# Routed expert layer of a two-block vision tower: units that span a head's experts, and first products in f32

## The diff under test

A unit is now two hidden numbers of all 64 experts of one head, so the softmax weights of a head, turned once with their 64 rows placed twice, stand right for all 16 units of that head; VectorE multiplies by them from SBUF, with a broadcast over units, and no product spreads them. The division by the softmax sum is moved behind the second products, into the multiply that makes `comb`. W1 is stored in SBUF as f32, one head of a half in each quarter of the partitions (16 rows and a row of biases), straight from DRAM; z is laid out the same way with a row of ones. First products are f32, K = 17 rows, the four heads in four row tiles. Twelve units make a fill of PSUM, in two uses of two banks; three such pairs rotate. A GELU takes 864 columns. All 128 units of hidden values are kept. W1's pack is no longer loaded ahead of the packs of the attention's sums and of the choice. GpSimd waits with the rounding of the last weights until the second block's normalisation is done, in pieces of a chunk each; two thirds of the sizes' measuring moves between the GELUs. Some filler products (`stay_warm`) around the stage are dropped or moved.

```diff
--- before.py
+++ after.py
...
-HU = UNITS // 2
-HELD = 96
-W1_COLS = M_ * H_ + S_ * M_ * H_ // (S_ * R_)
-EBLK = M_ // 32
+BIAS_ROW = R_
+ROWS1 = R_ + 1
...
-W_PARTS, Z_PARTS = (0, 1, 0, 1, 0, 2), (0, 0, 1, 1, 2, 0)
-PRODUCTS = len(W_PARTS)
-BIAS_ROW = R_ * PRODUCTS
-STACK = BIAS_ROW + 3
...
+FILLS = 6
+USES = 2 * FILLS
...
-    "choice": ("P", "C", "identb", "zsel"),
-    "experts": ("sel", "b2", "G1", "g1b", "G2", "g2b"),
+    "choice": ("P", "C", "identb"),
+    "experts": ("b2", "G1", "g1b", "G2", "g2b"),
...
-        w_stack = sb("w1_parts_by_row", [STACK, S_, M_ * H_], BF16)
-        w1_cut, w1_stacked = sem("w1_cut"), sem("w1_parts_stacked")
-        w1_parts_out = [sem(f"w1_part{n}_out") for n in range(3)]
-        scratch_w1 = nc.dram_tensor("scratch_w1", (3, S_ * R_, M_ * H_), BF16, kind="Internal").ap()
...
+        w1 = sb("w1_by_row", [128, HALVES, CH * 128])
+        loaded_w1 = sem("loaded_w1")
+        xnT1, ones_row = sb("xnT1_and_ones", [EC + 1, 2, NT]), sem("xnT1_ones_row")
+        zq = sb("z_by_head", [128, HALVES, ZW])
...
+        SEXT, HALF_COLUMNS = 6 * NT, HH * CH * NT
+        OPS = 2 * FILLS - 1
+        def places(k):
+            return [(c, j) for c in range(3 * k, min(3 * k + 3, CH)) for j in range(HH)]
+        def held_at(h, j, c):
+            k, slot = divmod(c, 3)
+            return h * HALF_COLUMNS + (2 * k * SEXT + j * NT if k == FILLS - 1 else
+                                       (2 * k + j // 2) * SEXT + (3 * (j % 2) + slot) * NT)
+        def product_at(h, j, c):
+            k, slot = divmod(c, 3)
+            use = USES * h + 2 * k
+            return 2 * (use % 3) + j if k == FILLS - 1 else 2 * ((use + j // 2) % 3) + j % 2, slot * NT
+        def shape_of(o):
+            h, r = divmod(o, OPS)
+            last = r == OPS - 1
+            bank = 2 * ((USES * h + r) % 3)
+            at = h * HALF_COLUMNS + r * SEXT
+            return h, r, bank, (at, 4 * NT, 4, NT) if last else (at, SEXT, 2, 3 * NT)
+        def ops_through(use):
+            h, r = divmod(use, USES)
+            return OPS * h + min(r, OPS - 1) + 1
...
-        def cut_weights(eng, ops, h):
...
+        WBANK = (6, 7, 6, 6)
+        SHARES_BANK = 6
...
-                def part_out(n):
...
+                for j in range(HH):
+                    sp.dma_start(w1[QUAD * j:QUAD * j + R_, :, :], ins["w1_rows"][j]).then_inc(loaded_w1, 16)
+                sp.dma_start(w1[R_:128:QUAD, :, :], ins["w1_bias"]).then_inc(loaded_w1, 16)
+                load(sp, "w2")
                 load(sp, "experts")
-                load(sp, "w2")
...
                 load(sp, "ffn")
                 load(sp, "attention1")
...
+                pe.wait_ge(ones_row, 1)
+                for h in range(HALVES):
+                    for a in range(2):
+                        last = nc.tensor.matmul(ps[:, 5 - h, 0:NT], held["P"][:, h, a, :], xnT1[:, a, :], start=a == 0,
+                                                stop=a == 1)
+                    last.then_inc(z_done, 1)
+                stay_warm(1, 7)
                 pe.wait_ge(z_padded, 1)
-                pe.wait_ge(z_ready, 1)
                 for h in range(HALVES):
-                    nc.tensor.matmul(ps[:, SBANK[h], 0:HALF], zT[:, 0:MAIN], held["C"][:, h * HALF:(h + 1) * HALF],
-                                     start=True, stop=True)
+                    pe.wait_ge(z_ready[h], 1)
+                    nc.tensor.matmul(ps[:, SBANK[h], 0:HALF], zq[:, h, 0:MAIN], held["C"][:, h, :], start=True, stop=True)
                     for j in range(HH):
-                        last = nc.tensor.matmul(ps[QUAD * j:QUAD * (j + 1), SBANK[h], HALF:HALF + M_], zT[:, MAIN:MAIN + QUAD],
-                                                held["C"][:, (HH * h + j) * M_:(HH * h + j + 1) * M_], start=True, stop=True)
+                        last = nc.tensor.matmul(ps[QUAD * j:QUAD * (j + 1), SBANK[h], HALF:HALF + M_], zq[:, h, MAIN:ZW],
+                                                held["C"][:, h, j * M_:(j + 1) * M_], start=True, stop=True)
                     last.then_inc(e_scored, 1)
-                def turn_weights(h):
...
+                def fill(f):
+                    if f >= 1:
+                        pe.wait_ge(gelu_done, ops_through(2 * f - 2))
+                    h, k = divmod(f, FILLS)
+                    for c, j in places(k):
+                        rows = slice(QUAD * j, QUAD * j + ROWS1)
+                        bank, at = product_at(h, j, c)
+                        last = nc.tensor.matmul(ps[:, bank, at:at + NT], w1[rows, h, c * 128:(c + 1) * 128],
+                                                zq[rows, h, 0:NT], start=True, stop=True)
+                    last.then_inc(h_done, 1)
+                def turn_weights(q):
+                    h, pair = divmod(q, 2)
+                    pe.wait_ge(weighed, h + 1)
+                    for jj in range(2):
+                        j, at = 2 * pair + jj, jj * NT
+                        for first, count, section, own in ((0, MAIN, j, 0), (MAIN, LEFT, HH, QUAD * j)):
+                            for rows in (slice(0, M_), slice(M_, 2 * M_)):
+                                last = nc.tensor.matmul(ps[rows, WBANK[q], at + first:at + first + count],
+                                                        ex[:, h, section, :], ident[:, own:own + count], start=True,
+                                                        stop=True)
+                    last.then_inc(w_turned, 1)
+                def turn_shares():
+                    pe.wait_ge(share_steps, 2)
+                    for h in range(HALVES):
+                        at = h * NT
+                        for first, count in ((0, MAIN), (MAIN, LEFT)):
+                            for j in range(HH):
+                                section, own = (j, 0) if first == 0 else (HH, QUAD * j)
+                                last = nc.tensor.matmul(
+                                    ps[QUAD * j:QUAD * (j + 1), SHARES_BANK, at + first:at + first + count],
+                                    total[:, h, section:section + 1].to_broadcast([128, QUAD]),
+                                    ident[:, own:own + count], start=True, stop=True)
+                    last.then_inc(s_turned, 1)
+                def biases(h):
+                    pe.wait_ge(wt_copied, 2 * h + 2)
+                    if h == 0:
+                        nc.tensor.matmul(ps[:, 7, 0:HALVES * NT], zeros[:, 0:128], zeros[:, 0:HALVES * NT], start=True,
+                                         stop=False, skip_group_check=True)
+                    for j in range(HH):
+                        nc.tensor.matmul(ps[QUAD * j:QUAD * j + R_, 7, h * NT:(h + 1) * NT],
+                                         held["b2"][:, HH * h + j, :], wt[0:M_, HH * h + j, :], start=False, stop=False,
+                                         skip_group_check=True)
+                def second(f):
+                    h, k = divmod(f, FILLS)
+                    pe.wait_ge(mult_done, ops_through(2 * f + 1))
+                    for c, j in places(k):
+                        u, at = (HH * h + j) * CH + c, held_at(h, j, c)
+                        last = nc.tensor.matmul(ps[QUAD * j:QUAD * j + R_, 7, h * NT:(h + 1) * NT],
+                                                held["W2"][:, u * R_:(u + 1) * R_], hidden[:, at:at + NT], start=False,
+                                                stop=c == CH - 1, skip_group_check=True)
+                    last.then_inc(y_done, 1)
+                pe.wait_ge(loaded_w1, 16 * (HH + 1))
+                fill(0)
+                stay_warm(8, 5)
+                turn_weights(0)
+                turn_weights(1)
                 await_pack(pe, "experts")
                 await_pack(pe, "w2")
-                pe.wait_ge(w1_stacked, 16 * (PRODUCTS + 1))
...
+                stay_warm(2, 5)
+                fill(1)
+                biases(0)
+                fill(2)
+                second(0)
+                fill(3)
+                turn_weights(2)
+                second(1)
+                fill(4)
+                pe.wait_ge(wt_copied, 3)
+                turn_weights(3)
+                second(2)
+                fill(5)
+                biases(1)
+                turn_shares()
+                second(3)
+                for f in range(FILLS, 2 * FILLS):
+                    fill(f)
+                    second(f - 2)
+                second(2 * FILLS - 2)
+                second(2 * FILLS - 1)
                 await_pack(pe, "ffn")
-                pe.wait_ge(w_measured, 2)
-                nc.tensor.matmul(ps[:, 5, 0:2], held["all_ones"][:, :], w_sums[:, :], start=True,
-                                 stop=True).then_inc(w_totalled, 1)
+                pe.wait_ge(w_measured, 3)
+                nc.tensor.matmul(ps[:, 6, 0:2], held["all_ones"][:, :], w_sums[:, 0:2], start=True, stop=False,
+                                 skip_group_check=True)
```

(144 more changed lines are left out.)

290 lines of the change are left out of this document (39 added, 251 removed).

## The computation

```
z = einsum('nd,sdr->nsr', x, P)              # 8 heads, 16 numbers each
scores = einsum('nsr,smr->nsm', z, C)        # 64 experts a head
topv, topi = top_k(scores, 4);  w = softmax(topv)
h = gelu(einsum('nsr,nskrh->nskh', z, W1[s, topi]) + b1[s, topi])    # 32 hidden numbers
comb = einsum('nskr,nsk->nsr', einsum('nskh,nskhr->nskr', h, W2[s, topi]) + b2[s, topi], w)
out = gelu(comb.reshape(n, 128) @ G1 + g1b) @ G2 + g2b
```

## Baseline

| | before |
|---|---|
| time, median of 3 runs | 152.78 us (152.15 to 154.9) |
| the profiled execution: span of its slowest core (core 3) | 153.6 us |
| spans of the 8 cores | 141.5 to 153.6 us |
| busy: TensorE, VectorE, ScalarE, GpSimd | 120.6, 79.4, 59.3, 40.6 us |
| DMA | 16.81 MB, of it 1.78 MB written |
| GELU of up to 432 columns (L1016) | 43 instructions, 524 ns each |
| first products (L812) | 128 instructions, 12.9 us busy |
| spreading the weights (L836) | 53 instructions, 13.0 us busy |
| second products (L854) | 256 records, 12.3 us busy |

### Its profile

One profiled execution on the slowest core, in us unless ns is written; L12 is line 12 of the kernel. 1 busy time (PEld: TensorE's weight loads), 2 busy tenths in 40 slices (PEclk: granted clock), 3 DMA queues, 4 the chain that ended last, 5 costly groups with the idle time before them and its releaser, 6 DMA issues.

```text
span 153.6 us, 3179 instructions; the slowest of 8 cores (141.5 to 153.6 us)
## 1 busy us (share of the span) xinstructions
PE 120.6 (79%) x1331; PEld 78.5 (51%) x1331; DVE 79.4 (52%) x196; ACT 59.3 (39%) x123; POOL 40.6 (26%) x48
## 2 busy tenths in 40 slices
PE   6669899169179999267988999998706998899962
PEld 2445797054169644155755667644305974554421
DVE  3005114335100257866547886884992247676792
ACT  3001205024000435862424775785500065365921
POOL 2000099992000001329400000003999300000300
PEclk9965999857965599975599999999995699999998
DMA  4999996999928989800000000000000000000000
GB/s 111 193 322 338 338 319 220 259 255 225 312 104 210 252 113 390 349 10 0 0 0 4 0 4 0 0 4 0 0 0 4 0 0 6 0 4 0 0 0 29
DMA packets 4507, 16.81 MB, mean 109 GB/s; under 512 B 1019, under 2 KB 1675, under 8 KB 3851
## 3 DMA queue, kind: packets, MB, share of 16 engines
q1 hardware_dynamic: 4494, 16.62, 37.7%
HBM read 14.84 MB, written 1.78 MB: 108 GB/s over the span
## 4 chain that ended last, share of the span: by engine, by line
PE 60%; DVE 16%; ACT 8%; issue 8%; DMA 5%; POOL 1%; SPq 1%; DVEq 0%; POOLq 0%
PE banks L836 7%; PE banks L854 7%; PE banks L582 6%; PE banks L812 6%; PE banks L710 6%; DMA x_and_tok_w<-in_emb_dram 5%; DVE ln_xn L116 5%; PE banks L739 4%; PE banks L902 4%; PE banks L677 3%; ACT L616 3%; PE banks L228 2%; PE banks L693 2%; PE banks L244 1%; PE banks L217 1%
## 5 line engine op out<-in xcount | busy, mean ns | idle before, releaser
L582 PE MATMUL banks<-zeros 128*128 128x512 bf16 x110 | 31.1, 419 | 5.3 <-issue 4.1
L1191 DVE TENSOR_TENSOR hidden<-hidden,banks 128x864 f32<-128x864 f32 (+1 forms) x22 | 22.5, 1027 | 8.4 <-PE banks L836 8.2
L1016 ACT ACTIVATE hidden<-banks 128x432 f32<-128x432 f32 (+1 forms) x43 | 20.2, 524 | 16.0 <-PE banks L812 16.0
L582 PEld LDWEIGHTS banks<-zeros 128*128 128x128 bf16 x110 | 10.8, 106 | 16.4 <-issue 7.0
L812 PE MATMUL banks<-z_parts_by_row,w_parts_by_row 99*128 99x144 bf16 x128 | 12.9, 240 | 4.0 <-ACT hidden L1016 2.3
L836 PE MATMUL banks<-weight_parts_by_row,pack_experts_b 96*128 96x432 bf16 (+2 forms) x53 | 13.0, 346 | 2.1 <-DVE weight_parts_by_row L1165 2.1
L812 PEld LDWEIGHTS banks<-z_parts_by_row,w_parts_by_row 99*128 99x128 bf16 x128 | 10.4, 105 | 7.5 <-issue 3.0
L854 PE MATMUL banks<-hidden,pack_w_f 128*16 128x144 f32 x256 | 12.3, 294 | 0.0
L616 ACT ACT_TABLE_LOAD x9 | 11.5, 1283 | 0.9 <-PEq L1572 0.7
L1379 POOL TENSOR_SCALAR pack_ffn_f<-pack_ffn_f,w_inverse 96x2048 f32<-96x2048 f32 (+1 forms) x2 | 2.9, 1435 | 31.4 <-DVE w_units L1203 31.4
L677 PE MATMUL banks<-x_and_tok_w 128*72 128x192 f32 x24 | 7.5, 485 | 3.0 <-DMA x_and_tok_w<-in_emb_dram 3.0
(11 more groups left out here) (187 smaller groups left out, 209.2 us busy)
## 6 DMA issues: line engine op xcount, KB each, us to landing
w_parts_by_row<-scratch_w SPq DMA_DIRECT2D x6, 512.0 KB
pack_ffn_f<-in_pack_ffn_f_dram SPq DMA_DIRECT2D x1, 1824.0 KB, 14.7
scratch_w<-w_part SPq DMA_DIRECT2D x3, 512.0 KB, 9.5
pack_attention_f<-in_pack_attention_f_dram SPq DMA_DIRECT2D x1, 1452.5 KB, 16.6
pack_sums_f<-in_pack_sums_f_dram SPq DMA_DIRECT2D x1, 1216.0 KB, 16.9
pack_w_f<-in_pack_w_f_dram SPq DMA_DIRECT2D x1, 1088.0 KB, 15.3
pack_w_f<-in_pack_w_f_dram SPq DMA_DIRECT2D x1, 1024.0 KB, 11.4
pack_qkv_f<-in_pack_qkv_f_dram SPq DMA_DIRECT2D x1, 978.0 KB, 11.1
```

Of the source, the lines that this page charges most:

```text
L582: nc.tensor.matmul(ps[:, bank, :], zeros[:, 0:128], zeros[:, :], start=True, stop=True)
L1016: nc.scalar.activation(hidden[:, at:at + width], ps[:, t % 3, 0:width], ACT.Gelu_apprx_tanh).then_inc(gelu_done, 1)
L1191: nc.vector.tensor_tensor(own, own, ps[:, pair_of_sextet(i):pair_of_sextet(i) + wide[0], 0:wide[1]], ALU.mult).then_inc(mult_done, 1)
```

## Timing with the edit

New time over old: 0.892, so faster.

| | before | after |
|---|---|---|
| time, median of 5 runs | 152.64 us (152.15 to 154.9) | 137.23 us (135.22 to 138.01) |
| the profiled execution: span of its slowest core | core 3: 153.6 us | core 6: 135.5 us (the execution took 137.23 us) |
| spans of the 8 cores | 141.5 to 153.6 us | 127.8 to 135.5 us |
| busy: TensorE, VectorE, ScalarE, GpSimd | 120.6, 79.4, 59.3, 40.6 us | 106.1, 67.7, 56.4, 25.2 us |
| DMA | 16.81 MB, 1.78 MB written | 11.44 MB, 0.11 MB written |

The ratio of the times is 0.892, with a 95% interval of 0.886 to 0.898. (Runs in which one die shows a lower clock than the other, the profiled one after the change among them, are left out of this ratio, so it lies under the quotient of the medians.)

A forecast was written before the change was run, and what follows sets the result against it. TensorE was taken to set the expert stage's pace from about 66 to 105 us. Savings of 11 (stage), 7 (rounding) and 3 us (loads), together 21, lead from 152.8 to 132 us, between 126 and 142.

The forecast's parts named there:

- 11 + 7 + 3 = 21: Whole kernel: 11 us from the expert stage, 7 from GpSimd's held-back rounding, 3 from W1's place in the load queue.
- The spreading product goes: Expert stage: 22 rounds of weight spreading at 0.47 us, 10.3 us, all on the chain, disappear.
- first products run on four row tiles: Expert stage: if row tiles overlap, twelve units' first products cost 0.92 us; without overlap the kernel might take about 158 us.
- A fill and a GELU stand in series: Expert stage: two PSUM rounds per fill leave these in series, 2.0 to 2.3 us a fill, 25 us for twelve.
- The gain was set at 11 us: Expert stage: expected to end 9 to 13 us earlier, taken as 11.
- the forecast had 4: Start of the expert stage: without cutting and sharing before it, the multiplies start some 4 us sooner than their 71.5 us.
- the pace of the old stage: Old experts, about 66 to 105 us: TensorE sets the pace, its products back to back at full granted clock.
- GpSimd's rounding: Behind the experts: holding it until normalisation is done frees a 5.35 us multiply, 5 us, plus about 2 us in later projections.
- the load term: Load queue at the front: W1 leaves it ahead of the attention's sums, whose 4.08 us wait should lose about 3 us.

## Afterwards

### Why the prediction was right, but for one term

**The outcome** of 137.2 us, 15.4 less than before, lies in the forecast of 132 us between 126 and 142. Its main cause is the expert stage, which takes 36.0 us from the normalisation to the combined experts instead of 49.5, on six of eight cores. The second cause is that GpSimd waits with its rounding and does it in pieces: with that alone put back the kernel took 144.0 us, 6.8 more. On the slowest cores of the two profiles the stage gave 11.0 us, the part behind it 6.8 and the part ahead of it 0.3, together 18.1 of their spans, where the sum had 11 + 7 + 3 = 21.

**The spreading product goes, and first products run on four row tiles.** The forecast counted 22 rounds of spreading at 0.47 us, 10.3 us; in the chain of the slowest core it had 7.4% of the span, 11.4 us, and it is gone. That this is most of the gain is read from the chain, for no run puts it back alone. The forecast was 0.92 us for a fill of PSUM with twelve units, if the tiles overlap; it takes 0.95 to 1.06 us. With all first products in one tile a fill took 3.13 us at the same clock, and the kernel 193.3 us in all, most of the stage at half the clock. The overlap is therefore what the f32 form stands on. The Trainium skill, TensorEngine Tiling (Array Packing), section Key Properties, says that different tiles can load weights and multiply in parallel; by these two numbers the trace agrees.

**A fill and a GELU stand in series.** The forecast was 2.0 to 2.3 us a round and 25 us for twelve. A round is 2.03 us where nothing else stands in it: 1.0 of TensorE, 0.90 of ScalarE and the handing over. It is 2.6 us where weights are turned or a measuring pass stands between the GELUs, and the eleven rounds from the second fill to the last GELU take 24.4 us on core 1. The GELU of 864 columns takes 886 ns and the multiply 1,051 ns, both as forecast. The gain was set at 11 us and is 13.5 on most cores. The term was too small at the start of the stage: the first multiply by the weights comes 9.6 us behind the normalisation in place of 16.0, 6.4 sooner where the forecast had 4. The forecast also took the pace of the old stage to be at full clock from 66 us on. Its first rounds were not: on the slowest core the clock was half from 67.0 to 77.2 us, and six first products took 0.72 us there instead of 0.38. On six cores the new stage has no such stretch.

**What the sum had no term for** is the clock. Behind each of the first two of ScalarE's three measuring passes between the GELUs TensorE is idle for 0.7 us. On two cores its clock fell from 2.4 to 1.2 GHz behind the first of them, and the stage took 38.5 us; with the loads of W1 held back the same happened on four cores. That gave back 2.5 of the 13.5 us on the slowest core, so that its 11.0 us meet the forecast of 11 is luck. With the passes behind the last GELU the rounds kept full clock and the stage took 34.5 us on all cores, but TensorE stood for the passes there, on four cores with the clock falling once more, and the time was 137.3 us, no better. That the idle stretch is what brings the clock down on some cores is not shown, for the others had the same stretch and kept it.

**GpSimd's rounding.** The forecast was 5 us for the normalising multiply that GpSimd held up and 2 for the clock behind it. From the combined experts to the result it is 39.1 instead of 45.9 us on the slowest core: the multiply takes 0.37 us instead of 5.35, and the projections behind it 3.2 instead of 5.4. The Trainium skill, SBUF — State Buffer, section Who interferes with whom, says of GpSimd and a VectorE instruction in a two-port mode that whoever issues first keeps the shared port pair for the whole instruction and the other blocks; the trace agrees, for a multiply that is 0.37 us by itself took 5.35 us beside a pass of 5.37 us that had begun 0.13 us ahead of it.

**The step that failed** is the load term: "W1 leaves the queue ahead of the attention's sums, whose wait of 4.08 us should lose about 3 us". That wait was not for the sums, which had landed some 15 us before it began. It ended 1.5 us after a packet of instructions had landed, and the stops of this kind on the other cores end 0.9 to 2.1 us after one, in every run; that TensorE waits for its instructions there is concluded from this and from the runs with the loads moved. The sums did land 1.7 us sooner, at 21.9 us, and nothing on the chain waited for them. Nor was W1 out of the way: it came close behind the sums, as four loads of 16 partitions each. Their 16 KB packets took 1.4 to 2.1 us on average, the load rate fell from 330 to about 140 GB/s, and the instruction packet that is due about then came only at 29.2 to 31.3 us. TensorE stopped there for 6.2 to 9.8 us, where it had been 2.0 to 4.9 us or nothing before; the second stop, the 4.08 us of the forecast, is 2.2 to 3.4 us now. So the front of the slowest core became 0.3 us shorter in place of 3, and that of the typical core 4.6 us longer. Three runs show that the stop hangs on W1's loads. With W1 loaded last, that stop was at most 4.3 us; with W1 held back, it was gone and the next one rose from 3 to 8 us; and with W1 spread over 128 partitions, twice the bytes with packets of the same length, packets took 0.8 us, the stop was at most 4.3 us, and the kernel took 132.3 us, 0.863 of before in place of 0.892. That this is the time forecast is chance in part, for other terms had missed too. The Trainium skill, SBUF — State Buffer, section Door 1: The DMA port swizzle, gives partitions 0 to 15 four of sixteen ports and 104 GB/s at 1 MiB; the trace's 128 to 152 GB/s, which has other loads in it, agrees in kind.

**What stays open:** how far ahead instructions are asked for, and what of the queue they wait for. With W1 on all partitions stops of 2 to 4 us remained on six cores while loads ran at full rate. The other two had no stop and spans of 117.4 and 118.5 us against 126.2 to 129.2, so by an estimate from these spans the stops still cost the others 8 to 12 us. The same edit put one load in place of five, which is not parted from the partitions. Whether loading W1 last is faster as a whole is not settled either.

### What to carry to other kernels

A stop of TensorE that no semaphore explains, at the same instruction in two kernels, may be a wait for its instructions; look for what is being loaded then, before a load that merely stands near is made its cause. Here loads to 16 partitions each moved at 128 to 152 GB/s with all DMA engines busy, and padding them to 128 partitions paid, from 0.892 to 0.863 of the old time, although it moved twice the bytes. Where a long pass of one engine can fall on a short instruction of another and hold it up, as GpSimd's 5.37 us did with VectorE's 0.37, let it begin behind that instruction: here the wait and the cutting into pieces were worth 6.8 us, half of what the rewritten stage gave.

### What was not expected of the hardware

- TensorE stopped for up to 9.8 us until 1.3 to 1.8 us after an instruction packet of 16 KB had landed, while slow data loads kept the DMA engines full. The packet itself took 1.1 to 1.4 us; it started late. With loads at full rate the stops were 1.9 to 4.3 us, and in the same execution two cores had none.
- With all f32 first products in one row tile of 17 rows, TensorE was busy for 73.25 of the 74 us from 66 to 140 us, and its mean granted clock was 0.55: from 73 us on it stood at 1.2 GHz.
- With the four row tiles in turn, the same number of records, at the same shapes, kept 2.4 GHz on six of eight cores through the stage.
